# Window attention: small matrix products through the score banks, row sums one slot later, half of the value gathers on GpSimd

### Which function is being tuned?

```python
qkv = xw @ qkv_w + qkv_b                       # 49 windows of 64 pixels per image
q_win, k_win = q.mean(...), k.mean(...)        # window means
topk_logit, r_idx = jax.lax.top_k(q_win * SCALE @ k_win.T, 4)
kv_sel = kv_pix[arange(N), r_idx]              # each window gets 4 windows' keys and values
attn = softmax(einsum(qh * SCALE, kh))         # 8 heads of 8
out = einsum(attn, vh)                         # row sums divide at the end
lepe = depthwise_conv3x3(v_full)
x = x + ((out + lepe) @ wo_w + wo_b)           # input is layer-normed over channels
t = x as tokens; u = layernorm(t)              # "mean2", "variance2"; the mixer follows
```

### What does the change do?

- `mean`, `variance`, the two halves of the transposed values and `project` leave `MISC` and are written into that one of the two score banks which the next `scores` fills second (`bank = n % 2`); that `scores` waits for the product's reader (`turned`). The two banks now swap order in every window, instead of once in seven. `queries`, `keys`, `values`, `mean2`, `variance2`, the convolution and the window logits stay in `MISC`, at other windows.
- The row sums' round trip through DRAM gets one slot more: `normalise` and `project` of a slot run two slots later instead of one, and the queue of SyncE is put in another order.
- GpSimd gathers two of a window's four values (`V_POOL`), ScalarE keeps two (`V_ACT`); `normalise` moves from VectorE to GpSimd; `keep_vt` moves from VectorE to ScalarE, without its bias (folded into the output bias once).
- The query staging tile has two buffers, and the convolution's taps are spread in another way.

```diff
+V_ACT = [1, 3]
+V_POOL = [0, 2]
+        side = [ps[:, b, 0:ROW] for b in range(2)]
-        def place(n, aw, half):
-            return n * 2 + (half ^ (aw == TURNED)) + 1
+        def place(n, half):
+            return n * 2 + (half == n % 2) + 1
 # GpSimd
+            def gather_v(g, u, w):
+                b, par = u // NWIN, u % 2
+                hold(pool, "pool", pv_done, (g - 2) * NWIN + w + 1)
+                win = {k: pool.snap(vregs[k], min_val=0, max_val=WINDOWS - 1) for k in V_POOL}
+                for k in V_POOL:
+                    half = slice(PX * (k % 2), PX * (k % 2) + PX)
+                    nc.gpsimd.tensor_copy(Vsel[par][half, w, k // 2], Vpx[b][half, bass.ds(win[k], 1)])\
+                        .then_inc(v_pooled, 1)
+            def normalise(g, u):
+                hold(pool, "pool", rb_loaded, g * 64 + 64)
+                flat = O[u % 2][:].rearrange("c w a q -> c (w a q)")
+                nc.gpsimd.tensor_tensor(flat, flat, Rb[:, :], ALU.mult).then_inc(on_ready, 1)
 # GpSimd, per window
+                    if w == 0 and g >= 2:
+                        normalise(g - 2, u % 2)
...
+                        fetch_v((u + 1) % UNITS, w)
+                        gather_v(g + 1, (u + 1) % UNITS, w)
 # ScalarE
-                for k in range(TOPK):
+                for k in V_ACT:
+                    if w == 1 and behind:
+                        keep_vt(lag, 0, (g * NWIN + w + LEAD) % 2)
...
 # VectorE
-                    if w == 5 and prev:
-                        normalise(g - 1, (u - 1) % 2)
 # TensorE, per window
                     scores_t(g, u, w)
+                    if w == 0 and fresh:
+                        mean(t, side[bank], max_done, place(held, bank))
+                        turned = (cen_ready, t + 1)
+                    if w == 1 and behind:
+                        values_t(lag, 0, bank, max_done, place(held, bank))
+                        turned = (vt_sb, lag * 2 + 1)
+                    if w == 2 and g >= 2:
+                        project(g - 2, (u - 2) % UNITS, bank, max_done, place(held, bank))
+                        turned = (proj_added, g - 1)
+                    if w == 3 and fresh:
+                        variance(t, side[bank], max_done, place(held, bank))
+                        turned = (std_ready, t + 1)
...
-                    if w == 6 and prev:
-                        project(g - 1, (u - 1) % UNITS, *empty)
-                        empty = (proj_added, g)
                     if more:
-                        scores(n, halves(aw)[0])
+                        scores(n, 1 - bank)
                     if w > 0:
                         weighted(g, u, w - 1)
...
+                    if more:
+                        if turned is not None:
+                            hold(pe, "pe", *turned)
+                        scores(n, bank)
```

More of the change, by code:

```diff
@@ L124, in attention @@
         U = sb("U", [128, ROW])
-        Pq = sb("Pq", [128, 3, ROW], BF16)
+        Pq = [sb(f"Pq{b}", [128, 3, ROW], BF16) for b in range(2)]
         Pk = [sb(f"Pk{b}", [128, 3, ROW], BF16) for b in range(2)]
@@ L197, in attention @@
         vt_sb = sem("vt_sb")
-        q_stored = sem("q_stored")
+        q_stored = [sem(f"q_stored{b}") for b in range(2)]
         k_stored = [sem(f"k_stored{b}") for b in range(2)]
@@ L419, in _ @@
             store_idx(0)
-            hold(sp, "sp", q_stored, 6 * 16 * NWIN)
+            for b in range(2):
+                hold(sp, "sp", q_stored[b], K_USES[b] * 96)
             hold(sp, "sp", cleared, 4)
@@ L460, in slot @@
                 if u == 2:
-                    hold(sp, "sp", v_gathered, d * (UNITS * NWIN * TOPK))
+                    hold(sp, "sp", v_gathered, d * (UNITS * NWIN * len(V_ACT)))
+                    hold(sp, "sp", v_pooled, d * (UNITS * NWIN * len(V_POOL)))
                     store_idx(1)
[L463 to L473, removed]
                 ahead = g + Q_BUFS - 1
-                if g + 1 < duos * UNITS:
-                    lay_max(g + 1)
                 if ahead < duos * UNITS:
-                    hold(sp, "sp", q_stored, (ahead // UNITS + 1) * (6 * 16 * NWIN))
+                    for b in range(2):
+                        hold(sp, "sp", q_stored[b], (ahead // UNITS + 1) * (K_USES[b] * 96))
                     hold(sp, "sp", st_ready, g * NWIN)
@@ L482, in slot @@
                     load_x(e, u + 1)
-                if behind:
+                if u == 0 and not first:
+                    store_u(d - 1, LAST - 2)
+                if before is not None:
+                    store_u(*before)
+                if prev:
+                    rsums_to_dram(g - 1, (u - 1) % 2)
+                if load is not None:
+                    store_x2(*load)
+                if not last and u == 10:
+                    hold(sp, "sp", idx_ready, e * 2 + 2)
+                    store_idx(0)
+                if g + 1 < duos * UNITS:
+                    lay_max(g + 1)
+                if prev:
+                    rsums_spread(g - 1, (u - 1) % 2)
+                if behind:
+                    store_vt(e, u - 1)
+                    store_vs(e, u - 1)
+                if not last and u == LAST:
+                    load_vh(e, 0)
+                if behind:
+                    store_q(e, u - 1)
                     store_k(e, u - 1)
-                if not last and LAST <= u < UNITS - 1:
+                if not last and LAST < u < UNITS - 1:
                     load_vh(e, u - LAST)
@@ L518, in _ @@
             regs = [pool.alloc_register(f"pool_win{k}") for k in range(TOPK)]
+            vregs = [pool.alloc_register(f"pool_vwin{k}") for k in range(TOPK)]
             def square(t, after):
@@ L562, in _ @@
             split_max(0)
+            pool.wait_ge(v_loaded[0], 32 * NWIN)
+            for w in range(NWIN):
+                fetch_v(0, w)
+                gather_v(0, 0, w)
             def slot(d, u, first, last):
@@ L568, in slot @@
                 for w in range(NWIN):
+                    if w == 0 and g >= 2:
+                        normalise(g - 2, u % 2)
+                    if w == 1 and u <= LAST and not last:
+                        square(e * NWIN + u, e * NWIN - 9 + min(u, 2))
+                    if w == (6 if 1 <= u <= NWIN and not last else 5) and load is not None:
+                        square2(load[0] * NWIN + load[1], e * NWIN + (0 if last else min(u, LAST) + 1))
                     if w == TURN - 1 and not (last and u == UNITS - 1):
                         split_max(g + 1)
+                    if not (last and u == UNITS - 1):
+                        if w == 0 and u + 1 == NWIN:
+                            hold(pool, "pool", v_loaded[1], d * (32 * NWIN) + 32 * NWIN)
+                        if w == 0 and u + 1 == UNITS:
+                            hold(pool, "pool", v_loaded[0], e * (32 * NWIN) + 32 * NWIN)
+                        fetch_v((u + 1) % UNITS, w)
+                        gather_v(g + 1, (u + 1) % UNITS, w)
                     if not (last and u >= UNITS - 2):
@@ L580, in slot @@
                         gather_k((u + 2) % UNITS, w)
[L581 to L584, removed]
             def body(d, first, last):
@@ L653, in keep_v, with keep_vt @@
                                      ACT.Identity, bias=bv[:, 0:1]).then_inc(vs_ready, 1)
+            def keep_vt(t, sub, bank):
+                w0, nw = 4 * sub, 4 - sub
+                hold(act, "act", vt_ready, t * 2 + sub + 1)
+                if sub == 0:
+                    hold(act, "act", vt_stored, t * 16)
+                nc.scalar.activation(Vt[:, :, w0 * HEADS:(w0 + nw) * HEADS, 0:HD],
+                                     ps[0:PX, bank, 0:nw * 128].rearrange("q (m w e) -> q m w e", m=2, e=HD),
+                                     ACT.Copy).then_inc(vt_sb, 1)
             def fetch_v(u, w):
@@ L661, in gather_v @@
                 hold(act, "act", pv_done, (g - 2) * NWIN + w + 1)
-                win = [act.snap(r, min_val=0, max_val=WINDOWS - 1) for r in regs]
-                for k in range(TOPK):
+                win = {k: act.snap(regs[k], min_val=0, max_val=WINDOWS - 1) for k in V_ACT}
+                for k in V_ACT:
                     half = slice(PX * (k % 2), PX * (k % 2) + PX)
@@ L723, in slot @@
                         first_q(lag)
-                    if w == 1 and behind:
+                    if w == 6 and load is not None and not behind:
+                        log_var2(load[0] * NWIN + load[1])
+                        inv_std2(load[0] * NWIN + load[1])
+                    if w == 2 and behind:
                         first_k(e, u - 1)
[L726 to L733, removed]
                     if not (last and u == UNITS - 1):
@@ L747, in slot @@
                                          ACT.Exp, scale=SCALE).then_inc(exp_done, 1)
+                    if w == 1 and behind:
+                        keep_vt(lag, 0, (g * NWIN + w + LEAD) % 2)
+                        second_q(lag)
```

(146 more changed lines are left out.)

159 lines of the change are left out of this document (68 added, 91 removed).

### Where does the old version spend its time?

The page is one execution under the profiler, slowest core; times in us unless marked ns, Lnnn a source line. Parts: engine busy times, 40 slices in busy tenths (PEclk is TensorE's granted clock), DMA queues, the critical chain, the costliest instruction groups (busy, mean ns, idle before and its releaser), DMA issues. The chain is left out here.

```text
span 3673.1 us, 140543 instructions
## 1 busy us (share of the span) xinstructions
PE 2817.6 (77%) x47950; PEld 1786.4 (49%) x47950; DVE 2251.1 (61%) x3740; ACT 2167.0 (59%) x4972; POOL 1163.7 (32%) x3712
## 2 busy tenths in 40 slices
PE   4515878888888888888888888888878357899955
PEld 1203545554554554555554555545555126777745
DVE  3235678678767866776787687678756253444412
ACT  1103767777787777677777777777878222333300
POOL 1012445445434543444454345344444000000000
PEclk9999998998999899889989989998989676999967
DMA  2342544554455455445545544554422585899889
GB/s 75 104 98 73 142 125 106 137 150 109 112 151 132 107 131 146 107 106 153 135 108 127 140 119 106 142 147 103 100 50 45 74 234 161 171 189 183 179 221 290
DMA packets 829345, 485.53 MB, mean 132 GB/s; under 512 B 571591, under 2 KB 808520, under 8 KB 823528
## 3 DMA queue, kind: packets, MB, share of 16 engines
q1 hardware_dynamic: 766032, 410.50, 45.4%
q10 hardware_dynamic: 62720, 67.46, 7.0%
HBM read 264.57 MB, written 209.19 MB: 129 GB/s over the span
## 5 line engine op out<-in xcount | busy, mean ns | idle before, releaser
L539 POOL COPY Ksel<-Kexp 96x128 int32 x3136 | 915.9, 333 | 1119.7 <-PE ps L1159 1034.5
L896 DVE TENSOR_REDUCE Mx<-ps 128x2 f32<-128x512 f32 x1568 | 1036.3, 681 | 253.9 <-PE ps L1141 247.8
L745 ACT ACTIVATE Pr<-ps 128x1024 f32<-128x1024 f32 x784 | 800.7, 1021 | 498.5 <-PE ps L1159 457.8
L665 ACT ACTIVATE Vsel<-Vpx 64x72 f32 x3136 | 815.5, 260 | 96.1 <-DMA Vpx<-v_dram 25.7
L1141 PE MATMUL ps<-Ksel,Qbd 96*128 96x256 bf16 x3136 | 642.5, 289 | 79.3 <-DVE Mx L896 67.8
L1177 PE MATMUL ps<-Pr,Vsel 128*9 128x64 f32 x25088 | 530.4, 228 | 67.6 <-ACT O L673 35.6
L1159 PEld LDWEIGHTS ps<-Qbd,Ksel 99*128 99x128 bf16 x6272 | 438.3, 102 | 168.3 <-issue 150.8
L1159 PE MATMUL ps<-Qbd,Ksel 99*128 99x128 bf16 x6272 | 510.3, 227 | 3.9 <-DMA Qbd<-MT 3.1
L1177 PEld LDWEIGHTS ps<-Pr,Vsel 128*9 128x9 f32 x25088 | 385.8, 94 | 259.3 <-issue 258.2
L1141 PEld LDWEIGHTS ps<-Ksel,Qbd 96*128 96x128 bf16 x3136 | 209.3, 100 | 380.7 <-issue 302.0
L885 DVE SCALAR_TENSOR_TENSOR XT<-VH,taps,XT 128x448 f32<-128x448 f32 x448 | 316.2, 706 | 30.5 <-DVE XT L885 1.0
(11 more groups left out here) (164 smaller groups left out, 3213.4 us busy)
## 6 DMA issues: line engine op xcount, KB each, us to landing
q_dram<-Pq SPq DMA_DIRECT2D x336, 112.0 KB, 2.1
k_dram<-Pk SPq DMA_DIRECT2D x336, 112.0 KB
Kexp<-k_dram ACTq DMA_DIRECT2D x112, 336.0 KB, 4.1
Qbd<-q_dram SPq DMA_DIRECT2D x224, 168.0 KB, 3.3
Vpx<-v_dram ACTq DMA_DIRECT2D x224, 126.0 KB
s_dram<-S SPq DMA_DIRECT2D x8, 2048.0 KB, 13.6
Sin<-s_dram SPq DMA_DIRECT2D x64, 256.0 KB, 5.3
z_dram<-Zs SPq DMA_DIRECT2D x128, 128.0 KB, 2.4
```

The lines of the kernel that those rows point to most:

```text
L539: nc.gpsimd.tensor_copy(dst[:, w, :, k, :], src[:, :, bass.ds(win[k] * (PX // 2), PX // 2)])\
L665: nc.scalar.activation(Vsel[par][half, w, k // 2], Vpx[b][half, bass.ds(win[k], 1)], ACT.Copy).then_inc(v_gathered, 1)
L745: nc.scalar.activation(Pr[k][:].rearrange("q c p h x -> q (c p h x)"), ps[:, ST0 + 2 * k:ST0 + 2 * k + 2, :].rearrange("q a b -> q (a b)") ...
L896: nc.vector.tensor_reduce(Mx[u % 2][:, 2 * half:2 * half + 2, w], ps[:, half, :].rearrange("q (p k) -> q p k", p=2), AX.X, ALU.max).then_i ...
```

### How fast was the old version?

| | before |
|---|---|
| time, median of 3 | 3680.7 us (3680.46 to 3686.25) |
| the profiled execution: time, span | 3674.97 us, 3673.1 us |
| PE (matmul) busy | 2817.6 us, 77% |
| DVE busy | 2251.1 us, 61% |
| ACT busy | 2167.0 us, 59% |
| POOL (GpSimd) busy | 1163.7 us, 32% |

### What was predicted before the run?

TensorE's fixed order was taken to set the pace, with only its idle time to win. Ended waits 135 us plus smaller ones 25, less 30 for the scores' wait, gave net 130 us: 3550 us, between 3450 and 3650.

### What happened to the run time?

Slower: a run takes 5.8% more time than it did.

The changed kernel takes 3893.2 us (median of 4 runs, 3878.2 to 3911.5) against 3680.6: slower by 5.8%, ratio 1.0584, 95% interval 1.0531 to 1.0637.

A forecast was written before the change was run, and what follows sets the result against it.

The forecast's parts named there:

- The failed step: GpSimd: a normalisation of 1.86 us a slot and two copies a window fit into its 973 us of waiting for TensorE.
- the 730 booked: GpSimd: about 730 us more work in all, from two copies a window and the normalisation.
- Neither sets the pace: ScalarE and VectorE: their lighter load adds nothing by itself, busy 228 and 223 of 300 us.
- The mis-sized term: Score banks, now carrying small products: the scores' wait for row maxima, 63.5 us, may grow by half, 30.
- A premise that failed too: TensorE: no product is taken away, so the change can only win from 49 idle us in 300.
- the 130 us of idle time: TensorE's waits: net gain of 130 us, from 135 and 25 won less 30 lost.
- The projection's wait for the normalisation: TensorE's projection waits 68.6 us for VectorE's normalisation; one slot more should end all of that.
- the transposed values' for the shared bank: TensorE's transposed values wait 37.6 us for the value copy to empty the shared bank; they leave that bank.
- the values' for the keys' remainder: TensorE's values wait 31.6 us for the keys' remainder; two windows between should save about half, 16.
- The other side named: GpSimd's burst at a slot's start makes key gathers late: 260 us less the 130 saved, 3810 us; slower 0.14.

The follow-up runs named there:

- the collision removed: Normalisation back on VectorE and no tap in the slot's last window, against the changed kernel: 3675.6 us, ratio to before 1.0022.

### Why was the prediction wrong?

The forecast was 3550 us, faster; the kernel took 3893.2 us against 3680.6, 5.8% slower.

**The main cause.** GpSimd's normalisation of the attention's output and VectorE's work for the convolution meet at the end of the slots (seven windows each) that work the convolution. Both read two tiles in SBUF. The convolution's taps (the nine steps of the 3x3 convolution in each of these slots) took 2.5 to 3.5 us where they met the normalisation, 41 of them, and 0.6 to 1.2 us where they met neither it nor GpSimd's squares. In 48 of 49 such slots the normalisation met the ninth tap or VectorE's work just before it. TensorE's next instruction is the product that needs the ninth tap, so TensorE stood idle (128 us in the stretch from 300 to 2700 us, 12 of them as before) and then ran some microseconds at its lower clock, 1.2 GHz. With the normalisation put back on VectorE alone the kernel took 3701.6 us; with the ninth tap alone moved out of the slot's last window, 3715.7; with both, 3675.6, where the kernel before took 3671.6 beside it. So this one collision is the loss: 218 us by the medians.

**The failed step.** The prediction booked the normalisation on GpSimd as GpSimd time, 1.86 us a slot for which its idle time had room. It took 2.07 us, and there was room: GpSimd's busy time grew by 571 us, less than the 730 booked. But the prediction left out whom the operation holds up, and it left the new spread of the taps out of the sum, though the change puts the ninth tap in the last window, right before the product that waits for it. "Neither sets the pace" was true of VectorE's busy share and false of this one operation.

The Trainium skill, "SBUF — State Buffer", section "Who interferes with whom", says that a VectorE instruction with two inputs in SBUF contends with a GpSimd instruction that reads SBUF, and that the ports the two share are locked for one of them alone. By that rule the trace agrees: a tap of 3.31 us and a keys' third part of 2.64 us each ended 0.48 us behind a normalisation of 2.06 to 2.07 us. The 100 row maxima that ran beside a normalisation, and read PSUM, took at most 0.70 us.

**The mis-sized term.** The scores' wait for the row maxima was to grow from 63.5 us by 30. It grew by 167, to 230.1. It grew in number, from 107 waits to 373, and hardly in length, from 0.59 to 0.62 us each. The change makes the two score banks change order in every window, and the sum did not count that; 213 of the 373 waits, 143 us, stand in windows where no small product lies between two fillings of a bank. With the collision removed, and swaps only in windows that have a product, that wait fell from 221.2 to 51.4 us and the kernel to 3595.3 us, 2.3% faster than before. The wait of before did not hold the price of a swap: 97 of its 107 stand in slots with the convolution, and only 45 in the window that had the other order.

**A premise that failed too.** The prediction said that, as no product is taken away, the change can only win from TensorE's idle time. The attention from the first exponential to the end of the last, before, after, with the collision removed, and then with swaps only in windows that have a product (length, then busy PE, PEld, DVE, ACT, POOL, granted clock, DMA share, GB/s):

```profile
327.60:2862.60 2535.00, 2125.94 (x36477) 1289.89 (x36475) 1834.51 (x3097) 1923.92 (x4566) 1125.27 (x3627) 0.92 0.47 119
335.30:3090.10 2754.80, 2193.39 (x36509) 1353.33 (x36509) 1905.52 (x2889) 1560.05 (x3110) 1690.18 (x5290) 0.92 0.44 110
336.00:2859.40 2523.40, 2060.87 (x36509) 1287.37 (x36509) 1831.06 (x3000) 1554.20 (x3110) 1542.64 (x5179) 0.97 0.48 120
336.40:2773.40 2437.00, 2026.85 (x36509) 1285.77 (x36508) 1807.26 (x3000) 1552.38 (x3110) 1526.94 (x5179) 0.96 0.50 124
```

For nearly the same products TensorE was busy 2126, 2193, 2061 and 2027 us, and idle 409, 561, 463 and 410 (the ends of its instructions are modelled, so the split is approximate). So of the collision's 231 us here 99 are idle time and 133 are products that ran longer. And the 130 us of idle time that were to be won did not come in any run: in the fastest one TensorE stands idle as long as in the kernel before, and the gain here is all in shorter products, at a granted clock of 0.96 instead of 0.92. That the ended waits raised the clock is likely, as the granted clock of the changed kernel was 0.57 in the 5 us from the start of the convolution's product, behind its stops; no run shows which wait did it.

**What held.** The projection's wait for the normalisation (68.6 us), the transposed values' for the shared bank (37.6) and the values' for the keys' remainder (31.6) were to shrink by 122 us; all three are gone, 138 us. Other waits of TensorE took their place.

**The other side named.** It was to be late key gathers by an overfull GpSimd, 3810 us. The direction came, not the cause: no wait of TensorE for key copies is listed after the change, and with all values gathered by ScalarE again the kernel still took 3876.4 us.

**What stays open.** The first and the ninth slot of a pair of images (slots 0 and 8) stay 5 and 7 us longer than before even without the collision (26.1 and 30.0 us against 21.2 and 23.3). In the trace of that run the mean of a new pair's first tile waits 15.4 us for its input. The window logits wait 47.4 us for VectorE (8.3 before), 7 times, and just before each of these VectorE itself waits for the load of the convolution's first rows, 43.8 us in all (8.0 before). The change put SyncE's queue in another order; no run undid that. Taps also still meet GpSimd's squares: the 35 that do took 1.45 us in that run (median); what this costs was not tried.

### What carries over to other kernels?

Before work moves from VectorE to GpSimd, list what VectorE runs at that moment with two inputs in SBUF and who waits for the result: the price here was the wait on that chain and, larger still, the slower products behind it; neither engine's busy time showed it. An operation that the bottleneck engine needs next should not be put last in a slot. When buffers change roles, count how often each role changes, and look at what lies between two uses of one buffer; a wait row of before need not hold that price. Idle time of TensorE is not all that a change can win or lose: the same products took 133 us longer here.

### What did the runs show of the hardware?

- GpSimd held VectorE up through several of its instructions on end. The tap of 3.31 us began 0.77 us before the normalisation, while GpSimd copied keys, and still ended behind both. Of the 41 taps that met a normalisation 17 began 0.1 to 0.9 us before it and still ended 0.48 us behind it, as did the others. The 215 taps that ran beside copies alone took 0.67 to 1.19 us (median 0.68). What decides which of the two goes first was not tested.
- A wait of 3.18 us was followed by 4.67 us at a granted clock of 0.52. With the collision gone the granted clock of the whole execution was 0.936 to 0.939 in three runs, instead of 0.901; in the kernel before, which had no such collision and took about as long, it was 0.909.
